# Fourteen products of constants on TensorE between the projection and the scan

### What does this kernel compute?

```python
zxbcdt = rmsnorm(x) @ in_proj_w                  # the projection
z, xb, B, C, dt = split(zxbcdt)
xBC = silu(causal_depthwise_conv(xb, B, C))
y = ssd_chunked(x_h * dt, dt * A, B_h, C_h)      # the scan, chunks of 128 rows
y = rmsnorm((y + D * x_h) * silu(z), norm_w) @ out_proj_w
```

### What does the change do?

At the end of TensorE's program in `project`, behind the last product of the last group, 14 products of two constant fp32 tiles of 128x128 are issued. They wait for nothing, and they write a PSUM bank (`turn[1]`) that nothing reads any more.

```diff
@@ project, @block.tensor, behind the last product
                     if g + 1 < NGRP and AT_TURN - 1 <= n < AT_TURN - 1 + KD:
                         turn_rows(g + 1, n - AT_TURN + 1)
+            for i in range(14):
+                eng.matmul(turn[1][:, 0:P], ones[:, :], ident[:, :], start=True, stop=True)
```

### Where does the old version spend its time?

How to read it: one execution, slowest core, us unless ns; L and a number is a source line. 1 busy time by engine, 2 the same in 40 slices (tenths; PEclk the granted TensorE clock), 3 DMA queues, 4 the chain that set the end, 5 groups by cost and what they waited for, 6 DMA issues and landing times.

```text
span 1510.2 us, 19850 instructions
## 1 busy us (share of the span) xinstructions
PE 1439.8 (95%) x6903; PEld 1058.4 (70%) x6903; DVE 781.1 (52%) x1258; ACT 446.8 (30%) x927; POOL 431.5 (29%) x457
## 2 busy tenths in 40 slices
PE   6899999799999997999999999999988999999995
PEld 4677878566666666888888888888867665665663
DVE  6979678689999993333332333333468222222221
ACT  4444445545555553211111121111121111111110
POOL 2502111257777662101011011101011232332331
PEclk9999999899999999999999999999999999999998
DMA  9123124622332215010000000210376233333322
GB/s 197 61 107 112 57 84 142 200 91 105 122 117 99 99 64 203 28 28 29 14 28 28 14 28 22 71 40 0 133 245 233 45 57 65 70 57 66 63 38 34
DMA packets 84354, 124.41 MB, mean 82 GB/s; under 512 B 27695, under 2 KB 44079, under 8 KB 84272
## 3 DMA queue, kind: packets, MB, share of 16 engines
q1 hardware_dynamic: 71488, 103.62, 21.0%
q0 software_dynamic: 8736, 18.62, 7.2%
q10 hardware_dynamic: 4048, 1.10, 0.3%
HBM read 81.37 MB, written 43.78 MB: 83 GB/s over the span
## 4 chain that ended last, share of the span: by engine, by line
PE 59%; DVE 1%; DMA 1%; issue 0%; ACT 0%; POOL 0%; POOLq 0%; ACTq 0%; DVEq 0%
PE fin_bank L1811 35%; PE fin_bank L1952 12%; PE fin_bank L1972 6%; PE fin_bank L1942 1%; PE fin_bank L1921 1%; PE fin_bank L1961 1%; PE fin_bank L1934 0%; DMA out_dram<-result_rows,put_idx 0%; PE fin_bank L1879 0%; DMA xs<-xn_rows,idx 0%; PE fin_bank L1867 0%; PE fin_bank L1986 0%; DVE ff_w_lo L1607 0%; DVE fi_bn L1642 0%; ACT ff_w_hi L1531 0%
## 5 line engine op out<-in xcount | busy, mean ns | idle before, releaser
L1811 PE MATMUL fin_bank<-ff_hT_hi,ff_w_hi 128*128 128x512 f32 x512 | 202.7, 396 | 3.2 <-DVE ff_w_lo L1577 3.2
L1811 PE MATMUL fin_bank<-ff_hT_lo,ff_w_hi 128*128 128x512 f32 x512 | 202.4, 395 | 0.0
L1811 PE MATMUL fin_bank<-ff_hT_hi,ff_w_lo 128*128 128x512 f32 x512 | 202.4, 395 | 0.0
L1952 PE MATMUL fin_bank<-wx,xT 128*128 x624 | 194.3, 465 | 0.8 <-ACT xT L1546 0.8
L1569 DVE TENSOR_TENSOR ff_prod<-ff_prod,fin_bank 128x512 f32<-128x512 f32 x64 | 44.0, 688 | 262.7 <-PE fin_bank L1811 262.7
L1418 POOL TENSOR_TENSOR ff_w_lo<-ff_stage,ff_w_hi 128x1024 fp32r<-128x1024 f32 (+1 forms) x24 | 56.5, 2358 | 410.3 <-ACT ff_w_hi L1521 405.9
L1952 PEld LDWEIGHTS fin_bank<-wx,xT 128*128 128x128 f32 x624 | 117.3, 193 | 60.2 <-issue 3.7
L646 PE MATMUL pj_bank<-hT_hi,w_in_hi 128*128 128x512 f32 x336 | 136.3, 406 | 6.8 <-POOL w_in_lo L294 4.1
L541 DVE SCALAR_TENSOR_TENSOR conv_acc<-raw,conv_w,conv_acc 128x512 f32<-128x512 f32 x144 | 115.7, 804 | 41.7 <-ACT raw L347 35.6
L646 PE MATMUL pj_bank<-hT_lo,w_in_hi 128*128 128x512 f32 x336 | 133.4, 397 | 0.0
L646 PE MATMUL pj_bank<-hT_hi,w_in_lo 128*128 128x512 f32 x336 | 132.7, 395 | 0.0
(11 more groups left out here) (287 smaller groups left out, 2501.9 us busy)
## 6 DMA issues: line engine op xcount, KB each, us to landing
cv_rows<-cst SPq DMA_DIRECT2D x12, 1024.0 KB, 4.3
cv<-cv_rows SPq DMA_DIRECT2D x16, 768.0 KB, 4.3
zs_rows<-zst SPq DMA_DIRECT2D x8, 1024.0 KB, 6.5
zs<-zs_rows SPq DMA_DIRECT2D x16, 512.0 KB, 5.2
wx<-in_L_ffn_Wg_dram SPq DMA_DIRECT2D x8, 704.0 KB, 8.5
wx<-in_L_ffn_Wu_dram SPq DMA_DIRECT2D x8, 704.0 KB, 9.0
w_raw<-in_L_attn_in_proj_w_dram SPq DMA_DIRECT2D x32, 128.0 KB, 3.7
x<-_attn_hidden_states_dram SPq DMA_DIRECT2D x16, 256.0 KB, 5.4
```

Of the source, the lines that this page charges most:

```text
L1811: mm = eng.matmul(ps, w[a], x[b], start=first and i == 0, stop=last and i == 2)
L1952: mm = eng.matmul(ps[:, 0:EI], xT[j % 2][:, k, :], wx[:, bass.ds(e, 1), at:at + EI].rearrange("p a n -> p (a n)"), start=(k == 0), stop=(k ...
```

### How fast was the old version?

| | before |
|---|---|
| time, median of 3 runs | 1512.77 us (1512.68 to 1512.79) |
| the profiled execution's own time | 1511.89 us |
| its span | 1510.2 us |
| TensorE busy | 1439.8 us, 95% of the span |
| VectorE busy | 781.1 us, 52% |
| ScalarE busy | 446.8 us, 30% |
| GpSimd busy | 431.5 us, 29% |
| granted clock, mean | 0.984 |

### Faster or slower?

Change in run time: -0.19%.

The kernel with the 14 products takes 1509.95 us (median of 20 runs, 1508.47 to 1510.56) against 1512.63 us for the kernel before beside it (20 runs, 1510.31 to 1515.0): 2.68 us less. The ratio is 0.9981, with a 95% interval of 0.9974 to 0.9988. In a second set of rounds the same two took 1509.69 and 1512.23 us, ratio 0.9982 (0.9973 to 0.9991). So the gain is real, and it lies just inside 0.2%.

What follows compares the result with a forecast made beforehand. Where the change acts, at the projection's end, SyncE was taken to bound the kernel, not TensorE. The first chunk's gain of 2.0 us, kept to the end, gave 1512.8 - 2.0 = 1510.8 us, range 1508.8 to 1512.8 us.

Steps and rivals of the forecast that it cites:

- The step that the wait hides the products: End of the projection: the 14 products end near 282.7 us, about 0.7 us ahead of SyncE's last issue; passage no longer.
- The step that the products take 2.8 us and leave 1.1 us idle: End of the projection: 28 TensorE instructions, priced at 20 in 2.00 us, take 2.8 us; about 1.1 us idle remains.
- The step that the clock stays up: From passage into scan: granted clock stays at 1.00; b_dot_c's four products take 1.13 us against 2.08, 0.95 us saved.
- The step that chunk 0 gains 2.0 us: Scan's first chunk: 0.95 us in b_dot_c, about 0.9 us ahead of it, with the second seg 2.0 us.
- The step that the later drops stay, only shifted: First chunks of the scan: TensorE still waits for exponentials and scores, so later clock drops stay, only shifted.
- The rival way of the prediction: Chunk 0 or 1: clock drop put off to denser products, costing some 1.5 us more, near 1514.3 us; no separate chance.
- The step that the gain is kept to the end: Behind the first chunks: TensorE is busy nearly throughout, so the 2.0 us gain lasts to the end, 1510.8 us.

### Why was the prediction right, and which steps missed?

The main cause is shown. The 14 products fill TensorE's wait at the end of the projection, the granted clock stays at 1.00 (2.4 GHz) instead of falling to 0.50 (1.2 GHz), and TensorE's first products of the scan, for which ScalarE and VectorE wait, run at full rate. In two further kernels, chunk 0's three waits of TensorE were filled with such products too, so that no other drop of the clock is left in that chunk. They differ in the 14 products alone, and the stretch from the scan's first transposes to the first output projection took 20.48 us with them and 22.65 us without, and the whole kernel 1507.95 and 1509.79 us. The change itself gave 2.68 us, and 2.54 us when it was timed again.

- The step that the wait hides the products: right. SyncE's last store ends the wait, and the scan starts 0.45 us behind it with and without the 14. With 28 products TensorE became the last to arrive, the scan started 2.60 us later, and the kernel was no faster than before (ratio 1.0003).
- The step that the products take 2.8 us and leave 1.1 us idle: too low, 3.29 and 0.82 us measured. The price was taken from a window at 1163 us that counts 20 instructions in 2.00 us, and it was misread twice. The instructions there are not products of the constants but others (L1934, 128x128 by 128x78); the products of the constants stand next to them in the same trace, with their price:

```profile
1166.12 3.33 PE L1921 MATMUL fin_bank<-ident,ones 128*128 128x128 f32 x28
```

And such a count holds also the instructions that its two edges cut: in the changed kernel the window from 280 to 282 us counts 20 of the new ones too. 28 instructions in 3.29 us and 56 in 6.41 us start 0.11 us apart, not 0.10. For 14 products it did no harm; for 28, at the 0.19 us for each that was reckoned with there, it made up nearly all of the 1.2 us by which the overrun was put too low.
- The step that the clock stays up and b_dot_c, the four products that score the chunk's rows against each other, falls from 2.08 to 1.13 us: right, in all five traces of kernels with products in the passage. With seven products, 2.39 us idle, the one trace shows it too, but the median was 1511.4 us against 1512.0 us before, so most of the gain was gone. Why is open, as no slower execution of that kernel was traced.
- The step that chunk 0 gains 2.0 us: right in the sum. Its first diagonal, the products that end the half-rate stretch, started 2.22 us earlier, 0.14 us of which the scan's start gave, so 2.08 us. The parts are 0.75 us ahead of b_dot_c, where 0.9 us was reckoned, 0.96 us in it, as forecast, and 0.37 us behind it, where 0.15 us was left for the second `seg`: two misses that cancel, by luck. And the 1.44 us for which VectorE waits for b_dot_c are not themselves the path; the path goes from TensorE's second `seg` over ScalarE's exponentials, which started at 289.31 us before and at 287.09 us after.
- The step that the later drops stay, only shifted: wrong in the single execution. Of two traces of the changed kernel, one has a low stretch in chunk 0 ahead of 296 us and one has none, and in both the next one is longer than before: from 296 to 308 us the clock averages 0.72 in both of them and 0.86 before. So the gain at the first output projection, behind chunk 0, was 0.78 us in one trace and 1.97 us in the other (24.97 against 24.19 and 23.00 us, from the scan's first transposes). The rival way of the prediction, a drop put off to a denser stretch, thus does happen, but it takes back part of the gain and not all of it.
- The step that the gain is kept to the end, as TensorE is busy behind it: in agreement with the medians, which do not show where a gain lies, but not so in the one pair of traces. TensorE idles 4.00 and 3.23 us at the joint between the scan and the MLP, which the step left out. The lead was 0.90 us ahead of it (570.78 against 569.88 us), the clock averaged 0.83 before and 0.74 after from 570 to 590 us, and at 1183 us the two were level. Then 1.7 us of difference arose where the execution before fell to the lower clock and the other did not. That the two spans differ by 1.9 us, near the forecast, is luck.

The time was forecast at 1510.8 us and was 1509.95 us. The gain was put at 2.0 us and measured as 2.68 and 2.54 us; the 0.5 to 0.7 us beyond it are within what the interval of the ratio leaves open (1.8 to 3.9 us), and whether the later drops add them on average stays open.

The clock averaged over the runs goes the same way for the 14 products: 0.9866 with them and 0.9853 before, timed together. With seven it is 0.9854, which is no higher than that. The Trainium skill, in "TensorE: Matmul & The Clock Gate", section Terms, puts the penalty of the low clock at the time spent in it times one minus its ratio, here one half. By it the pair with chunk 0's waits filled, where the time at 0.50 differs by 6.9 us (39.2 and 32.3 us, worked out from each run's time and its clock, which is given to a thousandth), would differ by an estimate of 3.5 us; 1.84 us were measured. A likely reason, not tested, is that TensorE waits anyway in part of the low time: without the 14 products it idles until 284.12 us, and the clock is at 0.89 from 280 to 284 us already.

### What carries over to other kernels?

A wait of TensorE that another engine ends can be filled with products of constants, and this cost nothing here as long as they ended before that engine did: 14 products in 3.29 us, in a wait of 3.94 us, gave 2.7 us, half of that number gave nearly nothing (ratio 0.9996), and twice the number gave it all back (1.0003). What it is worth is the stretch behind the wait that others wait for, at half rate against full rate (here 2.2 us up to the first output projection), and not the length of the wait (3.94 us). To price such products, read a row of the same instructions, with its count and its time, and not the count in a short window. Where a change moves drops of the clock, one pair of traces can put the gain in the wrong place: compare medians, and compare traces over a stretch from which the other drops have been removed.

### What did the runs show of the hardware?

- The same wait in the same program does not always cost the clock. Behind a wait of 2.05 us ahead of the first diagonal the granted clock averaged 0.75 over 290 to 296 us in one execution of the changed kernel and 1.00 in another, and at 1183 to 1187 us two executions with the same lines there had 0.57 and 1.00. The Trainium skill, in "TensorE: Matmul & The Clock Gate", section "Part 1: The HAM clock gate", says that the monitor behind the gate runs freely and does not start anew with a kernel, so that the same kernel meets its transitions at other instructions; these traces agree with that, and do not show what decides it.
- That spread is large beside such a gain: 20 runs of the kernel before reached from 1510.31 to 1515.0 us.
- Each filled wait keeps the clock only up to the next one: with the passage alone filled it fell again behind a later wait of chunk 0, in every trace; with the passage and three waits of chunk 0 filled it was 1.00 from 280 to 308 us, and the kernel took 1507.95 us, 4.03 us less than before.
- The joint between two parts of a program can cost the clock again: behind idle times of 4.00 and 3.23 us between the scan and the MLP it averaged 0.83 and 0.74 over 570 to 590 us in the two traces.
